# Spreading the output normalization of the first token half over the next expert stage

**Profile.** How to read it: one execution, slowest core, us unless ns; L and a number is a source line. 1 busy time by engine, 2 the same in 40 slices (tenths; PEclk the granted TensorE clock), 3 DMA queues, 4 the chain that set the end, 5 groups by cost and what they waited for, 6 DMA issues and landing times.

```text
span 5169.4 us, 52456 instructions; the slowest of 8 cores (5145.7 to 5169.4 us)
## 1 busy us (share of the span) xinstructions
PE 3930.9 (76%) x19328; PEld 1863.7 (36%) x19328; DVE 1377.5 (27%) x2196; ACT 580.3 (11%) x802; POOL 852.4 (16%) x649
## 2 busy tenths in 40 slices
PE   3313254674684433999999999999599999999994
PEld 1112123343332211444444444444244444444441
DVE  3233325444402222012221122212301122112224
ACT  1001102112112221100000000000220000000001
POOL 1212123342401112111111111111011111111110
PEclk8656577887786666999999999999799999999997
DMA  5332351221244335767666866776766866776664
GB/s 111 77 94 53 82 134 70 82 102 53 79 150 149 146 145 114 82 66 80 75 74 74 87 68 77 83 86 75 170 66 67 83 72 79 79 79 72 76 90 138
DMA packets 725797, 470.08 MB, mean 91 GB/s; under 512 B 593200, under 2 KB 701744, under 8 KB 704048
## 3 DMA queue, kind: packets, MB, share of 16 engines
q0 software_dynamic: 690512, 244.38, 43.1%
q1 hardware_dynamic: 25824, 155.23, 8.2%
q10 hardware_dynamic: 9216, 67.11, 3.7%
HBM read 643.94 MB, written 67.11 MB: 138 GB/s over the span
## 4 chain that ended last, share of the span: by engine, by line
PE 73%; DMA 10%; DVE 6%; issue 4%; ACT 3%; POOL 3%; DVEq 0%; SPq 0%; ACTq 0%; POOLq 0%
PE ps L279 70%; DVE mv_s L362 2%; PE psT L401 2%; DMA wq_buf<-wqT 2%; DMA out<-ot_s 2%; DMA q_fm<-woT 1%; DMA wo_buf<-scr_wo 1%; DVE M_s L670 1%; POOL x_t L752 1%; ACT xn_t L389 1%; DVE st_s L605 1%; POOL kt_s L642 1%; POOL M_s L655 1%; DMA x_t<-x 1%; ACT attn_g L389 1%
## 5 line engine op out<-in xcount | busy, mean ns | idle before, releaser
L279 PE MATMUL ps<-xn2T_h,w_buf 128*128 128x512 bf16 x9216 | 2000.2, 380 | 95.4 <-ACT silu_t L852 50.9
L279 PEld LDWEIGHTS ps<-xn2T_h,w_buf 128*128 128x128 bf16 x9216 | 903.4, 98 | 1189.2 <-issue 107.2
L279 PE MATMUL ps<-w_buf,h_s 128*128 128x512 bf16 x4608 | 997.6, 379 | 10.1 <-DVE h_s L856 10.1
L856 DVE TENSOR_TENSOR h_s<-silu_t,ps 128x512 bf16<-128x512 f32 x288 | 197.9, 687 | 1923.5 <-PE ps L279 1922.5
L279 PEld LDWEIGHTS ps<-w_buf,h_s 128*128 128x128 bf16 x4608 | 449.9, 98 | 556.5 <-issue 17.4
L401 PE MATMUL psT<-ident_s,xn_t 128*128 128x128 bf16 x768 | 97.1, 306 | 521.1 <-ACT xn_t L389 453.7
L898 DVE SCALAR_TENSOR_TENSOR y_s<-ps,dw_s,y_s 128x512 f32<-128x512 f32 x480 | 360.3, 751 | 480.0 <-PE ps L279 480.0
L270 POOL DMA_DIRECT2D w_buf<-w1T x142 | 162.3, 1143 | 1483.9 <-PE ps L279 1271.8
L852 ACT ACTIVATE silu_t<-ps 128x512 f32<-128x512 f32 x288 | 172.0, 597 | 1675.8 <-PE ps L279 1674.4
L279 PE MATMUL ps<-xn1T_s,wkT_s 128*128 128x512 bf16 x512 | 133.3, 427 | 219.5 <-DVE rtmp L484 212.3
L279 PE MATMUL ps<-wo_buf,o_g 128*128 128x512 bf16 x1024 | 230.9, 390 | 74.1 <-DMA wo_buf<-scr_wo 74.1
(11 more groups left out here) (79 smaller groups left out, 1895.0 us busy)
## 6 DMA issues: line engine op xcount, KB each, us to landing
w_buf<-w1T POOLq DMA_DIRECT2D x142, 512.0 KB, 7.1
w_buf<-w3T POOLq DMA_DIRECT2D x142, 512.0 KB, 7.7
w_buf<-w2T POOLq DMA_DIRECT2D x70, 1024.0 KB, 10.3
x_t<-x ACTq DMA_DIRECT2D x32, 1024.0 KB, 6.1
wq_buf<-scr_wq SPq DMA_DIRECT2D x32, 1024.0 KB, 4.8
wo_buf<-scr_wo SPq DMA_DIRECT2D x16, 2048.0 KB, 8.2
x_t<-xpre ACTq DMA_DIRECT2D x16, 1024.0 KB, 5.1
scr_x<-x_t SPq DMA_DIRECT2D x16, 1024.0 KB, 3.9
```

Of the source, the lines that this page charges most:

```text
L279: inst = t_.matmul(_ap, l, r_, start=(i == 0), stop=(i == n - 1))
L856: v.tensor_tensor(h_s[:, _i * THF + _t0: _i * THF + _t0 + _l], silu_t[:, 0:_l], ps[_pp + 1][:, 0:_l], ALU.mult),
```

**Timings so far.**

| what | value |
|---|---|
| timed runs | 5173.23 and 5620.14 us |
| profiled execution, its own time | 5170.95 us |
| its span, slowest core (1) | 5169.4 us |
| spans of the 8 cores | 5145.7 to 5169.4 us |
| PE / DVE / ACT / POOL busy | 3930.9 / 1377.5 / 580.3 / 852.4 us |
| PE idle in front of the matmuls of `emit_h`, all | 95.4 us, 50.9 of them until ACT's SiLU |
| chain of waits: PE / DMA / DVE / ACT | 73% / 10% / 6% / 3% |
| output store, issue to landing, min/median/max | 3.9/5.1/11.9 us, 16 stores |
| last half: stores ready from, last store issued, end | 5121.0, 5165.3, 5169.4 us |

**Computes.**

```python
x = x + _layernorm(attn(_layernorm(x)))        # "x2" below
# mixture of experts: 8 experts, the 2 best weighted by dw, and one shared
h = silu(einsum('td,eid->tei', xt, W1)) * einsum('td,eid->tei', xt, W3)
y = einsum('tei,edi,te->td', h, W2, dw)
z = silu(xt @ Ws1.T) * (xt @ Ws3.T) @ Ws2.T
x = x + _layernorm(y + z)                      # the output
```

**Modification.** The first half's `emit_out(0)` is split: its two first x2 loads and the statistics stay in place (`emit_out_stats`), and the 8 tiles are emitted one each at the head of the 8 column blocks of the next `emit_h` (`out_cb`). The work of a tile is changed in both halves: both steps run on DVE, in place in the x2 buffer `x2b_t`, with no ACT step, and the store reads `x2b_t`; the `ot_s` buffers are gone. The load of x2 for tile tt+2 (in ACT's queue) goes into the buffer that the store of tile tt reads. The second half still runs all its tiles at the end.

```diff
--- before.py
+++ after.py
@@ -798,7 +798,6 @@
             w2_buf = [eb(nc.sbuf_tensor(f"w2_buf{i}", [128, 8 * 512], BF16)) for i in range(2)]
             silu_t = eb(nc.sbuf_tensor("silu_t", [128, 512], F32))
             x2b_t = [eb(nc.sbuf_tensor(f"x2b_t{i}", [128, D], F32)) for i in range(2)]
-            ot_s = [eb(nc.sbuf_tensor(f"ot_s{i}", [128, D], F32)) for i in range(2)]
             b_xnh, b_y = Buf("xnh"), Buf("y")
             b_h_ = [Buf("h0"), Buf("h1")]
             b_w1 = [Buf("w1b0"), Buf("w1b1")]
@@ -806,7 +805,6 @@
             b_w2 = [Buf("w2b0"), Buf("w2b1")]
             b_silu = Buf("silu")
             b_x2b = [Buf("x2b0"), Buf("x2b1")]
-            b_ot = [Buf("ot0"), Buf("ot1")]
             d_xnh = dsem("d_xnh"); d_w1 = dsem("d_w1"); d_w3 = dsem("d_w3")
             d_w2 = dsem("d_w2"); d_x2b = dsem("d_x2b"); d_x2c = dsem("d_x2c")
 
@@ -825,10 +823,12 @@
                              [:, :, lo - g * GRP:hi - g * GRP],
                              reads=[b_sxn], writes=[b_xnh])
 
-            def emit_h(hf, ex, hb, ici_order=None, skips=()):
+            def emit_h(hf, ex, hb, ici_order=None, skips=(), out_cb=None):
                 h_s, b_h = h_s_[hb], b_h_[hb]
                 R.flush()
                 for ici in (ici_order if ici_order is not None else range(8)):
+                    if out_cb is not None:
+                        out_cb(ici)
                     w1b, bw1 = w1_buf[ici % 2], b_w1[ici % 2]
                     w3b, bw3 = w3_buf[ici % 2], b_w3[ici % 2]
                     if ici not in skips:
@@ -901,39 +901,45 @@
                                         _y, ALU.mult, ALU.add),
                                     [bps[pp], b_dw, b_y], [b_y])
 
-            def emit_out(hf):
-                for tt in range(NTH):
+            def emit_out_stats(hf):
+                for tt in range(2):
                     row0 = hf * THF + tt * 128
                     act_dma(d_x2b if tt % 2 == 0 else d_x2c,
                             x2b_t[tt % 2][:], scr_x2.ap()[row0:row0 + 128, :],
                             reads=[b_sx2], writes=[b_x2b[tt % 2]])
-                    if tt >= 1:
-                        break
                 ln_stats_staged([(y_s[:, tt * D:(tt + 1) * D], b_y, tt % 8)
                                  for tt in range(NTH)])
+
+            def emit_out_tile(hf, tt):
+                if tt >= NTH:
+                    return
+                row0 = hf * THF + tt * 128
+                x2b, bx2b = x2b_t[tt % 2], b_x2b[tt % 2]
+                o = 32 * (tt % 8)
+                zbc = zro_s[:, 0:1].broadcast_to([128, D])
+                vec(lambda v, _x=x2b, _b=o, _z=zbc: v.scalar_tensor_tensor(
+                    _x[:], _x[:], mv_s[:, _b + 2:_b + 3], _z,
+                    ALU.add, ALU.add),
+                    [bx2b, b_mv[tt % 8], b_zro], [bx2b])
+                vec(lambda v, _x=x2b, _t=tt, _b=o: v.scalar_tensor_tensor(
+                    _x[:], y_s[:, _t * D:(_t + 1) * D],
+                    mv_s[:, _b + 1:_b + 2], _x[:], ALU.mult, ALU.add),
+                    [b_y, b_mv[tt % 8], bx2b], [bx2b])
+                pw = [(s_out, s_out.v)] if s_out.v else []
+                R.emit("sync", lambda s, _r=row0, _x=x2b: s.dma_start(
+                    out=out_d.ap()[_r:_r + 128, :], in_=_x[:]),
+                    reads=[bx2b], writes=[], inc=s_out, inc_n=16,
+                    pre_waits=pw)
+                if tt + 2 < NTH:
+                    row2 = hf * THF + (tt + 2) * 128
+                    act_dma(d_x2b if tt % 2 == 0 else d_x2c,
+                            x2b[:], scr_x2.ap()[row2:row2 + 128, :],
+                            reads=[b_sx2], writes=[bx2b])
+
+            def emit_out(hf):
+                emit_out_stats(hf)
                 for tt in range(NTH):
-                    row0 = hf * THF + tt * 128
-                    ots, bot = ot_s[tt % 2], b_ot[tt % 2]
-                    x2b, bx2b = x2b_t[tt % 2], b_x2b[tt % 2]
-                    o = 32 * (tt % 8)
-                    act(lambda s_, _o=ots, _x=x2b, _b=o: s_.activation(
-                        _o[:], _x[:], AF.Identity,
-                        bias=mv_s[:, _b + 2:_b + 3]),
-                        [bx2b, b_mv[tt % 8]], [bot])
-                    vec(lambda v, _o=ots, _t=tt, _b=o: v.scalar_tensor_tensor(
-                        _o[:], y_s[:, _t * D:(_t + 1) * D],
-                        mv_s[:, _b + 1:_b + 2], _o[:], ALU.mult, ALU.add),
-                        [b_y, b_mv[tt % 8], bot], [bot])
-                    pw = [(s_out, s_out.v)] if s_out.v else []
-                    R.emit("sync", lambda s, _r=row0, _o=ots: s.dma_start(
-                        out=out_d.ap()[_r:_r + 128, :], in_=_o[:]),
-                        reads=[bot], writes=[], inc=s_out, inc_n=16,
-                        pre_waits=pw)
-                    if tt + 2 < NTH:
-                        row2 = hf * THF + (tt + 2) * 128
-                        act_dma(d_x2b if tt % 2 == 0 else d_x2c,
-                                x2b_t[tt % 2][:], scr_x2.ap()[row2:row2 + 128, :],
-                                reads=[b_sx2], writes=[b_x2b[tt % 2]])
+                    emit_out_tile(hf, tt)
 
             load_xnh(0)
             for ei, ex in enumerate([8] + list(range(8))):
@@ -941,9 +947,9 @@
                 emit_y(0, ex, ei % 2)
             load_xnh(1)
             emit_h(1, 7, 1, ici_order=[7, 6, 5, 4, 3, 2, 1, 0], skips=(7, 6))
-            emit_out(0)
+            emit_out_stats(0)
             h_seq = [6, 5, 4, 3, 2, 1, 0, 8]
-            emit_h(1, h_seq[0], 0)
+            emit_h(1, h_seq[0], 0, out_cb=lambda c: emit_out_tile(0, c))
             emit_y(1, 7, 1, dq_order=[3, 2, 1, 0], skips=(3, 2), init=True)
             for i in range(1, 8):
                 emit_h(1, h_seq[i], i % 2)
```

**Outcome.** The edit hardly moved the run time (-0.27%).

The changed kernel is a little faster: ratio to the kernel before 0.9973, with a 95% interval of 0.9962 to 0.9985, which is 14 us of about 5168 (8 to 20 by the interval). The middle of its times is 5154.1 us. In some executions of either kernel the cores of a die ran at a lower clock; all times here are of the others, unless the text says otherwise. The profiled execution of the changed kernel took 5146.18 us, the shortest of them all; that this is the time forecast is chance.

What follows compares the result with a forecast made beforehand. TensorE was taken to bound the expert stages, except where the first half's output held it up. From 5171 us, minus 37 for the hole, plus 5 for the blocks and 7 for the end, gave about 5146 us, range 5132 to 5172.

Steps and rivals of the forecast that it cites:

- The hole after the statistics: Before the first SiLU after the first half's statistics: TensorE's idle time falls from 50.9 to 14 us, gain 37 us.
- The later blocks: Column blocks after the first: a tile needs 11.2 of 13.8 us; 5 us charged in all for stores beside weight loads.
- The two terms: First half's spread tiles: the 37 us gain at TensorE's hole and the 5 us charge for all blocks.
- The end: Second half's output tiles: store, load and DVE passes form a chain, 15 us per two tiles against 12; loss 7 us.
- The way to the slower side: Blocks and end: stores and loads stay at 10 to 12 us, giving about 5199 us; no chance of its own.

Runs made afterwards that it cites:

- the kernel whose end ran its tiles one after the other: Against the changed kernel, the second half's first pass moved back to ACT, in place in x2b_t; ratio 0.9969 (0.9952 to 0.9986) to the kernel before.

**Why the direction was right and the gain too large.**

**The result.** The forecast was 5171 us less 25, 5146 us. The change gained 14 us (0.9973, interval 0.9962 to 0.9985; 5154.1 us), made of two opposite parts. Between the first half's statistics and the first W2 matmul the kernel became 33.0 us shorter, 150.1 to 117.1, because TensorE no longer waits for eight output tiles in a row: the wait fell from 50.9 to 11.8 us on the profiled cores. At the end it became 13.5 us longer, 52.7 to 66.2, because the output tile is now finished in the buffer that the next x2 load needs. The main cause of the measured outcome is thus the spreading, held back by that shared buffer: with the spreading alone, and the store from buffers of its own, the kernel took 5123.6 to 5128.6 us, about 0.992; with the in-place work alone, the tiles together, it took 5194.8 to 5198.5 us, 1.0052. The gain of the first is about 43 us and the loss of the second about 28 us, and their difference, 15 us, is close to what was measured.

**The hole after the statistics: right.** The forecast was that TensorE's idle time of 50.9 us falls to 14, since one tile (two DVE passes, a store, a table load and a SiLU) still stands ahead of the first SiLU. It was 11.8 us on the profiled core and 11.8 to 14.8 over all cores. The row of ACT's table load names the store as what it waited for:

```profile
3673.83 1.28 ACT L852 ACT_TABLE_LOAD   x1 [10.41 <-DMA out<-x2b_t]
```

The store in it was put at 8 us and took 4.65 on that core; the sum came out closer than this term.

**The later blocks: right in sum.** It charged 5 us for stores slower than the 5.2 us with which a tile fits into a column block of 13.8 us with 2.6 to spare. On the core of that row TensorE's waits were 1.25, 2.17 and 2.26 us, together 5.7, and 1.7 to 6.1 over all cores; stores in these blocks that are on its chain took 7.7 to 8.1 us, next to the weight loads. A store of 8.11 us, ACT's load behind it and then the SiLU:

```profile
3697.39 8.11 DMA out<-x2b_t
3705.57 0.33 ACTq L264
3706.05 0.61 ACT silu_t L852
3706.70 0.05 issue
```

The two terms came to a gain of 32 us, against 33.0 measured (30 to 31 by the other two executions of this code).

**The end: the term that was mis-sized, by the store in it.** The forecast said that nothing hides the new order there, and had its mechanism, "Store, load and DVE passes of one buffer are now a chain: about 4.5, 5.5 (the loads' minimum is 5.3) and 4.7, or 15 us for two tiles", and from that "a loss of 7 us". The loss was 13.5. On the profiled core the stores in the chain took 8.01, 6.09 and 5.63 us and the loads 6.17, 5.38 and 5.01, so that three rounds (a store, the next load into its buffer, two passes of together 4.8 us) took 51 us instead of 45:

```profile
5089.02 8.01 DMA out<-x2b_t
...
5097.10 6.17 DMA x2b_t<-scr_x
```

The loads were sized right: over the chains of all eight cores they average 5.5 us. The stores average 6.6 us, not 4.5, which makes 6.2 us in three rounds, nearly all of the missing 6.5. The longest is the first one, 8.0 to 8.8 us; on the profiled core it was issued at 5089.02, 0.8 us after the other buffer's load. The forecast had put the store between the shortest landing in the trace before (3.9) and the median (5.1). With 13.5 in place of 7 the forecast sum is 5171 - 37 + 5 + 13.5, about 5152 us, next to the 5154 measured. Part of that agreement is luck: the kernel before takes about 5168 us, and from there the same terms give 5149.5. Of the 4.6 us left, 2 to 3 can be that the first stretch took 119.3 and 120.0 us in other executions of this code; the rest stays open.

That the buffer and not the second DVE pass costs this was shown apart. With both passes still on DVE but a separate buffer `ot_s` as their target, the end took 52.8 us and the kernel 5133 to 5141 us (0.9936). With one pass taken from DVE and the buffer still shared, the end took 67.2 us and the kernel did not change (0.9969); this agrees but shows less, since there ACT's pass had to wait behind a load, a chain of its own.

**What the forecast did not price.** It took ACT's wait for the store as part of spreading and charged it as a small cost. The traces show the same shared buffer behind it: with the tiles spread and the store from `ot_s`, ACT issues the load at once, the first hole is 4.4 us, and the stretch takes 107.4 us (110.2 in a second profile) in place of 117.1. So the in-place work costs 7 to 10 us in the middle besides the 13.5 at the end. No run changed the buffer alone there: this one also moved the first pass back to ACT, so that the buffer is the cause in the middle rests on what ACT is seen to wait for. The Trainium skill, page "DMA: Bandwidth & Descriptors", section "Anatomy of one DMA — SWDGE (gpsimd) path", says that a DMA's semaphore wait happens on the sequencer that issues it, before dispatch; the trace agrees: in one block ACT sat idle for 14.00 us ahead of a SiLU, until the store had landed, where SiLUs are else 6.9 us apart.

**The way to the slower side** that it named, stores of 10 to 12 us in every block and about 5199 us, did not come about; the slowest output store of the profiled core took 8.1 us, and of any core 9.8. Its price was too low by the forecast's own terms: with stores and loads of 10 us the end is 5122 plus three rounds of 24.7, passes of 4.7 and a store of 10, about 5211 us, which is 41 us more than before and not 25; and a tile with a store of 10 to 12 us overruns its block by 2 to 4 us, not 6.

**What to carry to other kernels.**

Work that stands as a block in front of a busy TensorE is worth cutting up and spreading, but each piece must fit into the block's slack with its waits: what counts is what the shared in-order queue waits for, here a load behind a store. Finishing a result in its input buffer saves SBUF, and turns two independent streams, loads and stores, into one chain; where nothing else hides them (the last stage), keep a separate output buffer. And when a stage is costed by transfers, use the landing time with as many transfers in flight as the new order has, not one near the shortest of the trace: here 4.5 us for a store that took 6.6 on average.

**What the runs showed of the hardware.**

A 1 MB store took 3.85 us from issue to landing in the kernel whose end ran its tiles one after the other, so that, by the median load of 4.8 us there, none was in flight beside it (core 4). At the end of the changed kernel, where a load of the other buffer can be, the stores on the chain of waits took 4.8 to 8.8 us over all cores. DMA over the end of each kernel, the DMA view's total line, first of the kernel before (core 1, 5120 to 5170 us):

```profile
DMA packets 2016, 14.68 MB, mean 294 GB/s; under 512 B 224, under 2 KB 224, under 8 KB 224
```

of the kernel after (core 4, 5088 to 5145 us):

```profile
DMA packets 1872, 13.63 MB, mean 239 GB/s; under 512 B 208, under 2 KB 208, under 8 KB 208
```

and of the kernel with buffers of its own at the end (core 4, 5086 to 5133 us):

```profile
DMA packets 2004, 14.58 MB, mean 310 GB/s; under 512 B 224, under 2 KB 224, under 8 KB 224
```

The shared buffer lowers what the DMA engines move, 239 in place of 294 GB/s. In these windows the median load gets shorter for it (5.8 us after, 8.0 before), but the median store, which now stands in the chain, does not (5.6 after, 5.4 before), so the lost overlap is lost time. The Trainium skill's page "DMA: Bandwidth & Descriptors", section "Anatomy of one DMA — SWDGE (gpsimd) path", gives about 2 us plus the bytes at 436 GB/s for a GpSimd-issued DMA, by which a 1 MB transfer is estimated at 4.4 us; the lone stores measured less, 3.85 us. They are issued from SP, for which that sum is not stated, so for them the measurement decides.
